# Top-p attention: the threshold from three evaluations by secant steps, and a window of 24 values

**Trace summary.** The page is one execution under the profiler, slowest core; times in us unless marked ns, Lnnn a source line. Parts: engine busy times, 40 slices in busy tenths (PEclk is TensorE's granted clock), DMA queues, the critical chain, the costliest instruction groups (busy, mean ns, idle before and its releaser), DMA issues.

```text
span 1371.5 us, 12064 instructions
## 1 busy us (share of the span) xinstructions
PE 848.2 (62%) x3816; PEld 525.8 (38%) x3816; DVE 1046.4 (76%) x2078; ACT 591.6 (43%) x672; POOL 40.0 (3%) x57
## 2 busy tenths in 40 slices
PE   2679867929994999843245371648423617174798
PEld 1223455415442444431044260636202516163754
DVE  7789997075777566749999999992899999999620
ACT  3600011025855655524646565523545656551510
POOL 0000000004700000000000000000000000000000
PEclk9989988967997899975578595879755958667899
DMA  6855200083022121110000000000000000020711
GB/s 237 307 222 210 82 0 32 0 332 158 1 88 108 64 92 57 65 62 0 0 1 1 0 1 1 1 1 4 0 0 0 1 1 1 0 92 31 275 63 31
DMA packets 18824, 90.01 MB, mean 66 GB/s; under 512 B 2544, under 2 KB 7888, under 8 KB 8400
## 3 DMA queue, kind: packets, MB, share of 16 engines
q1 hardware_dynamic: 18768, 89.34, 17.1%
HBM read 71.51 MB, written 17.83 MB: 65 GB/s over the span
## 4 chain that ended last, share of the span: by engine, by line
DVE 58%; PE 23%; ACT 6%; issue 5%; DVEq 4%; DMA 4%; SPq 0%; ACTq 0%
DVE matrix_parts L1389 13%; DVE matrix_parts L1479 6%; DVE matrix_parts L1466 5%; DVE matrix_parts L1311 4%; PE ps L830 4%; PE ps L1007 4%; DVE matrix_parts L1530 4%; PE ps L637 3%; DVE s L1150 3%; PE ps L894 2%; DVE matrix_parts L1154 2%; DMA arena<-in_adj 2%; DVE arena L1104 2%; PE ps L779 1%; PE ps L884 1%
## 5 line engine op out<-in xcount | busy, mean ns | idle before, releaser
L884 PE MATMUL ps<-ident,matrix_parts 128*128 128x128 f32 x512 | 81.7, 328 | 238.2 <-DVE matrix_parts L1530 177.8
L1389 DVE SCALAR_TENSOR_TENSOR matrix_parts<-matrix_parts 128x2048 f16<-128x2048 f32 x78 | 179.3, 2349 | 2.2
L884 PEld LDWEIGHTS ps<-ident,matrix_parts 128*128 128x128 f32 x512 | 73.6, 172 | 255.6 <-issue 135.8
L527 ACT ACTIVATE matrix_parts<-ps 128x2048 f32<-128x2048 f32 x32 | 60.1, 1877 | 168.7 <-PE ps L884 168.6
L865 PE MATMUL ps<-s 64*128 64x512 f32 x256 | 80.1, 756 | 81.2 <-ACT matrix_parts L518 75.7
L545 ACT ACTIVATE matrix_parts<-matrix_parts 128x2048 f16<-128x2048 f32 x50 | 100.1, 2001 | 56.6 <-DVE matrix_parts L1378 33.2
L402 ACT ACTIVATE arena<-ps 128x512 f32<-128x512 f32 (+3 forms) x24 | 22.5, 953 | 191.3 <-PE ps L680 93.3
L518 ACT ACTIVATE matrix_parts<-ps,matrix_parts 128x2048 f32<-128x2048 f32 x32 | 62.9, 1966 | 88.0 <-DVE matrix_parts L1311 87.4
L637 PE MATMUL ps<-matrix_parts,s 128*128 (+1 forms) x372 | 88.0, 395 | 20.4 <-DVE matrix_parts L1154 15.5
L547 ACT ACTIVATE matrix_parts<-matrix_parts 128x2048 f16<-128x2048 f32 x50 | 99.4, 1987 | 0.0
L1311 DVE TENSOR_REDUCE matrix_parts<-ps 128x1 f32<-128x2048 f32 x32 | 72.9, 2287 | 32.8 <-PE ps L865 32.6
(11 more groups left out here) (297 smaller groups left out, 1564.8 us busy)
## 6 DMA issues: line engine op xcount, KB each, us to landing
arena<-in_adj SPq DMA_DIRECT2D x32, 1024.0 KB, 4.8
matrix_parts<-in_adjT SPq DMA_DIRECT2D x16, 1024.0 KB, 7.2
matrix_parts<-layer_weights SPq DMA_DIRECT2D x16, 1024.0 KB, 5.0
layer_weights<-arena SPq DMA_DIRECT2D x11, 1024.0 KB, 3.8
layer_weights<-zb SPq DMA_DIRECT2D x5, 1024.0 KB, 3.8
arena<-in_W SPq DMA_DIRECT2D x1, 1024.0 KB, 4.8
out<-zb SPq DMA_DIRECT2D x4, 256.0 KB, 2.8
pb<-in_W_inT SPq DMA_DIRECT2D x2, 128.0 KB, 5.2
```

Of the source, the lines that this page charges most:

```text
L884: mm = nc.tensor.transpose(ps[:, o:o + P], ebuf[:, g % 2, u, j * P:(j + 1) * P], ident[:, :])
L1389: v.scalar_tensor_tensor(out=unread[u], in0=e, scalar=cand_f[p][:, u:u + 1], in1=e, op0=ALU.is_gt, op1=ALU.mult, accum_out=mass[p][:, u:u ...
```

**Old kernel.**

| what | value |
|---|---|
| median of three runs | 1372.83 us (1371.75 to 1374.1) |
| profiled execution: its own time, its span | 1373.62 us, 1371.5 us |
| busy share of the span | VectorE 76%, TensorE 62%, ScalarE 43% |
| chain that ended last | VectorE 58%, TensorE 23%, ScalarE 6% |
| largest lines of that chain | L1389 (evaluations) 13%, L1479 (MAX8) 6%, L1466 (elements below) 5%, L1311 (row maxima) 4%, L1530 (mask) 4% |
| granted TensorE clock, mean | 0.822 |
| applications of the cut (L1530) | 32, one for each tile and step |

**Task.**

```python
q = X @ W1.T @ W2.T
k = X @ W3.T
probs = softmax(q @ k.T / TAU, axis=-1)             # 2048 x 2048
idx = argsort(-probs, axis=-1)
sp = take_along_axis(probs, idx, axis=-1)
cs = cumsum(sp, axis=-1)
keep_sorted = cs - sp < TOP_P                       # TOP_P = 0.9
mask = zeros(probs.shape, bool).at[rows, idx].set(keep_sorted)
A = probs * mask
A = A / maximum(A.sum(-1, keepdims=True), 1e-12)
# for n in range(2):  Xa = A @ Xa,  Z = Z + Xf @ U1[n].T + Xa @ U2[n].T
```

**Modification.**

`EVALS` goes from 4 to 3. The evaluations sum the elements at or below the candidate, and `update` makes a secant step on logarithms (with a slope from the number of elements below in the first step) instead of narrowing a bracket. In group 0 the first evaluation is shared: VectorE does sum and count for tiles 0 and 1 (`evaluate_first`), ScalarE Relu and Sign for tiles 2 and 3. The window grows from 16 to 24 values by a second round of `match_replace` and `max`. The row maximum of a next group's fourth tile moves behind the rounds, with `begin` of that group one tile later. The diff, cut:

```diff
-EVALS = 4
+EVALS = 3
-WIN = 16
+WIN = 24
...
+        def rounds(g):
+            return EVALS - (EARLY if g else 1)
...
-                    for k in range(EVALS - early(g)):
-                        evaluate(g, k + early(g))
-                        if g == 0:
-                            exps(1, k)
-                            continue
-                        mixed(g - 1, k)
-                        turned(g - 1, k + 1)
+                    for i in range(GRP - 1):
+                        if i < rounds(g):
+                            evaluate(g, EVALS - rounds(g) + i)
+                        if g >= 1:
+                            mixed(g - 1, i)
+                            turned(g - 1, i + 1)
                         if g + 1 < NG:
-                            exps(g + 1, k + 1)
+                            exps(g + 1, i + 1)
...
-            def update(p, to, last=False):
-                bd, cd = bound[p], cand[p]
-                ...
+            def update(st, p, k):
+                lo, to, t = low[p], low_goal[p], cand_f[p]
+                v.tensor_tensor(num, to, lo, ALU.subtract)
+                v.tensor_tensor(den, to, lo, ALU.add)
+                if k:
+                    v.tensor_tensor(both_q, lo, low_last[p], ALU.subtract)
+                    v.tensor_tensor(part, lo, low_last[p], ALU.add)
+                dve.drain()
+                v.reciprocal(inv_b, den)
+                if k:
+                    v.tensor_tensor(both_q, both_q, move[p], ALU.mult)
+                    v.tensor_tensor(part, part, move[p], ALU.mult)
+                    dve.drain()
+                    v.tensor_scalar(both_q, both_q, TINY, None, ALU.max)
+                    v.tensor_tensor(part, part, move[p], ALU.mult)
+                    v.tensor_tensor(num, num, inv_b, ALU.mult)
+                    dve.drain()
+                v.reciprocal(inv_a, both_q)
+                dve.drain()
+                v.tensor_tensor(part, part if k else lo, inv_a, ALU.mult)
+                if k == 0:
+                    v.tensor_tensor(num, num, inv_b, ALU.mult)
+                dve.drain()
+                if k:
+                    v.scalar_tensor_tensor(out=part, in0=slope[p], scalar=SLOPE_MAX[st][k], in1=part,
+                                           op0=ALU.mult, op1=ALU.min)
+                    dve.drain()
+                    v.scalar_tensor_tensor(out=slope[p], in0=slope[p], scalar=SLOPE_MIN[st][k], in1=part,
+                                           op0=ALU.mult, op1=ALU.max)
+                else:
+                    v.tensor_scalar(slope[p], part, -2.0 / CURVE[st], 1.0 / CURVE[st], ALU.mult, ALU.add)
+                    v.tensor_copy(low_last[p], lo)
+                dve.drain()
+                v.tensor_tensor(move[p], num, slope[p], ALU.mult)
+                if k:
+                    v.tensor_copy(low_last[p], lo)
+                dve.drain()
+                v.tensor_scalar(move[p], move[p], STEP_MAX, -STEP_MAX, ALU.min, ALU.max)
+                dve.drain()
+                v.tensor_scalar(den, move[p], -1.0, 1.0, ALU.mult, ALU.add)
+                v.scalar_tensor_tensor(out=num, in0=move[p], scalar=1.0, in1=t, op0=ALU.add, op1=ALU.mult)
+                dve.drain()
+                v.reciprocal(inv_b, den)
+                dve.drain()
+                ins = v.tensor_tensor(t, num, inv_b, ALU.mult)
+                if k < EVALS - 1:
+                    ins.then_inc(sg("candidate"), 1)
+                dve.drain()
+                if k < EVALS - 1:
+                    aim(st, p, k + 1)
...
+            def low_sum(g, u):
+                e = ebuf[:, g % 2, u, :]
+                v.scalar_tensor_tensor(out=unread[u], in0=e, scalar=cand_f[g % 2][:, u:u + 1], in1=e,
+                                       op0=ALU.is_le, op1=ALU.mult, accum_out=low[g % 2][:, u:u + 1])
+
+            def evaluate_first(st):
+                for u in range(HEAD):                                     # HEAD = 2
+                    low_sum(0, u)
+                for u in range(HEAD):
+                    e = ebuf[:, 0, u, :]
+                    v.scalar_tensor_tensor(out=unread[HEAD + u], in0=e, scalar=cand_f[0][:, u:u + 1], in1=e,
+                                           op0=ALU.is_le, op1=ALU.is_gt, accum_out=part[:, u:u + 1])
+                row_max(st, 1, 0)
+                ...
+                scalar_lows(0, range(HEAD, GRP))
+                update(st, 0, 0)
...
                 for u in range(GRP):
                     if u + 1 < GRP:
                         low_part(u + 1)
-                    if u == 0 and g + 1 < NG:
+                    if g + 1 < NG and u < GRP - 1 - rounds(g):
+                        row_max(st, g + 1, rounds(g) + 1 + u)
+                    if g + 1 < NG and u == GRP - 1 - rounds(g):
                         begin(st, g + 1)
...
-                for u in range(GRP):
-                    v.match_replace(seg_left[:, u, :], window[:, u, 1:9],
-                                    seg_top[:, u, :, :].rearrange("p s c -> p (s c)"), 0.0)
-                dve.drain()
-                for u in range(GRP):
-                    v.max(window[:, u, 9:WIN + 1], seg_left[:, u, :])
-                dve.drain()
+                for i in range(2):
+                    for u in range(GRP):
+                        held = seg_left[0][:, u, :] if i else seg_top[:, u, :, :].rearrange("p s c -> p (s c)")
+                        v.match_replace(seg_left[i][:, u, :], window[:, u, 8 * i + 1:8 * i + 9], held, 0.0)
+                    dve.drain()
+                    for u in range(GRP):
+                        v.max(window[:, u, 8 * i + 9:8 * i + 17], seg_left[i][:, u, :])
+                    dve.drain()
```

More of the change, by code:

```diff
@@ L37 @@
 R_MIN = 1e-15
-ONE_BITS = float(0x3F800000)
 OCTAVE = float(1 << 23)
-LO_SHIFT = -14.41 * OCTAVE
 START_SLOPE = (0.1815, 1.0103)
 START_AT = (96.0667 * OCTAVE, -13.6112 * OCTAVE)
-LO_MASS, HI_MASS = 0.2, 0.4
-AIM, LAST_AIM = 6.0, 8.0
+LOW_SHARE = 0.10001
+AIMS = ((6.0, 6.0, 8.0), (2.0, 8.0, 9.0))
+CURVE = (0.6, 0.7)
+SLOPE_MIN, SLOPE_MAX = ((None, 0.7, 0.5), (None, 0.7, 0.5)), ((None, 1.5, 1.2), (None, 1.2, 1.1))
+STEP_MAX = 0.9
+TINY = 1e-30
+HEAD = 2
 def gnn_kernel(nc, t, out):
@@ L164, in gnn_kernel @@
         target = [small(GRP) for _ in range(2)]
[L166 to L173, removed]
+        cand_f = [small(GRP) for _ in range(2)]
+        low, low_last, mass = ([small(GRP) for _ in range(2)] for _ in range(3))
+        low_all, low_goal, slope, move = ([small(GRP) for _ in range(2)] for _ in range(4))
+        both_q, num, den, inv_a, inv_b, part, t1, t3 = (small(GRP) for _ in range(8))
         verdict = small(2, GRP)
         seg_top = small(GRP, SEG, 8)
-        seg_left = small(GRP, SEG * 8)
+        seg_left = [small(GRP, SEG * 8) for _ in range(2)]
         window = small(GRP, WIN + 1)
@@ L183, in gnn_kernel @@
         act_relu, act_sign = small(GRP), small(GRP)
-        goal = [small(GRP) for _ in range(2)]
-        act_goal = [small(GRP) for _ in range(2)]
-        inv_width, zbits = small(GRP), small(GRP)
+        zbits, zstart = small(GRP), small(GRP)
         unread_relu, unread_sign = (small(N // 2).bitcast(F16) for _ in range(2))
@@ L226, in gnn_kernel, with early_sums @@
         DONE = N - GRP * P
-        def early(g):
-            return EARLY if g else 0
+        def rounds(g):
+            return EVALS - (EARLY if g else 1)
+        def early_sums(g):
+            return 2 * GRP * EARLY if g else 2 * (GRP - HEAD)
         def sums_before(st, g):
-            def sums(groups):
-                return sum(2 * (EVALS - early(i)) for i in range(groups)) + 2 * GRP * EARLY * (min(groups, NG - 1))
-            return st * sums(NG) + sums(g)
+            group = [early_sums(i) + 2 * rounds(i) for i in range(NG)]
+            return st * sum(group) + sum(group[:g]) + early_sums(g)
         def slot_uses(s):
@@ L550, in evaluate_early @@
                 def evaluate_early(g, k):
-                    done = sums_before(st, g) - 2 * GRP * (EARLY - k)
+                    tiles = range(GRP) if g else range(HEAD, GRP)
+                    done = sums_before(st, g) - 2 * GRP * (EARLY - k) if g else sums_before(st, 0) - 2 * (GRP - HEAD)
                     act.wait_ge(sg("candidate"), (st * NG + g) * EVALS + k + 1)
-                    for u in range(GRP):
-                        if u:
-                            act.wait_ge(sg("act_sums"), done + 2 * u)
+                    for i, u in enumerate(tiles):
+                        if i:
+                            act.wait_ge(sg("act_sums"), done + 2 * i)
                         relu_and_sign(g, u)
@@ L561, in _ @@
                 for g in range(NG):
-                    if g >= 1:
+                    if g == 0:
+                        evaluate_early(0, 0)
+                        exps(1, 0)
+                    else:
                         turned(g - 1, 0)
@@ L1312, in row_max, with aim @@
```

(102 more changed lines are left out.)

**After the run.** Run time went down by 2.3%.

| | before | after |
|---|---|---|
| median of four runs | 1372.29 us (1370.32 to 1374.1) | 1340.74 us (1340.51 to 1341.05) |
| ratio | | 0.9771, 95% interval 0.9757 to 0.9784 |
| profiled execution: its own time, its span | 1373.62, 1371.5 us | 1340.51, 1338.4 us |
| busy VectorE, TensorE, ScalarE | 1046.4, 848.2, 591.6 us | 1012.0, 849.5, 567.8 us |
| granted TensorE clock | 0.822 | 0.822 |

Two views of the kernel after show the evaluation passes: the page's part 5 (columns as in the earlier trace rows), with the row maxima and the mask beside them, and the groups of VectorE between 590 and 1250 us, for the four passes that count instead of sum.

The account below looks back on a forecast made before the run. The prediction took VectorE's instruction stream in the attention to set the end. Its terms, -50 + 7 + 1 - 4 + 15 = -31 us, gave 1342 us, 8 times in 10 between 1333 and 1350.

Parts of the forecast that it names:

- VectorE sets the end, and its stream counts one to one: In the attention: whatever VectorE's instruction stream gains or loses reaches the end nearly one to one; passes idle only 2.2 us.
- Passes, -50 us: VectorE's evaluation passes: 22 fewer over both steps, following each other at 2.28 us, -50 us.
- Updates, +7 us: Small dependent instructions between evaluations: 32 x 2.62 = 84 us before, 8 x 3.2 + 16 x 4.1 = 91 us now.
- Two small terms, +1 and -4 us: Group 0's first evaluation adds two levels in each step, +1 us; shorter group start, -0.5 us x 8 = -4 us.
- Window, +15 us: Merging: second match and maximum 0.95 + 0.60 us, scan and compares over 24 values 0.3 us more; 1.9 x 8 = +15 us.
- Search alone, -46 us: VectorE's searches without the window term: the forecast's -50, +7, +1 and -4 us, together -46 us.
- ScalarE and TensorE keep up: A round of about 13 us outlasts their work on one tile; the moved row maximum gets about 9 us for its logits.
- late start of a group's early sums on ScalarE: Smaller risk: a group's later start leaves ScalarE's 16 us of early sums on the path, a few us per group.
- The way to the other side: A secant step misses the window; one group bisects, 160 passes, at least 365 us, about 1710 us; slower had chance 0.05.

**Why the prediction was right.**

The main cause: the search for the threshold runs on VectorE almost without a pause, 56 evaluation passes remain of 78, and the 22 that fell out at 2.27 us each (50 us) outweigh the dearer steps (+7.5 us in the traces) and the wider window (+14.8 us when put alone on the old search). The kernel went from 1372.29 to 1340.74 us, a ratio of 0.9771 (0.9757 to 0.9784). Forecast were 1342 us, in a range from 1333 to 1350.

- **VectorE sets the end, and its stream counts one to one.** It did in this change: the two searches of the profiled executions took 619.0 us before and 587.0 after, 32.0 us less where the sum gave 31, and the rest of the span moved by 1.1 us. The evaluation passes waited 2.2 us before and not at all after.
- **Passes, -50 us.** The traces have 52 + 4 passes after and 78 before, 2.27 us from start to start. With one pass of three left out of each of 16 rounds of the changed kernel, 30.4 of 36.3 us arrived in the searches; the whole kernel went from 1340.74 to 1314.97 us. The Trainium skill, "VectorE: DVE Perf Modes", section "The TRN2 errata — SBUF-src ops pay a fixed extra latency per instruction", gives (N + 151) / 0.96 ns for an fp32 `tensor_tensor`, 2291 ns for 2048 elements; the trace has 2.29 us for such an addition and 2.35 us for the pass with its accumulated sum, whose successor starts after 2.27 us.
- **Updates, +7 us.** The step was forecast at 3.2 us after the first evaluation and 4.1 us after the others, at 0.29 us for each dependent level. In group 0 of the first step it took 3.10, and 4.36 (with a gap of 0.34 in issue) and 4.01 us. All of them together took 92.0 us after (24) and 84.5 before (32), so +7.5 us. Instructions that depend on each other start 0.24 us apart and those that do not 0.08 us, each being 0.16 us long. On the distance of 0.08 us the Trainium skill, "VectorE: DVE Perf Modes", section "Two Vector instructions with no wait between them", says that an instruction is held back until the earlier ones are finished only when its operands start in another quadrant of the partitions than those of the instructions before it, or when the one in front takes a scalar from another quadrant than its tensor; the trace agrees, with 0.08 us between starts in one quadrant.
- **Two small terms, +1 and -4 us.** The shared first evaluation was to cost 1 us in all for its two more levels; they took 0.32 us in the first step. The start of a group was forecast 0.5 us shorter by estimate; for the first group it took 0.98 us instead of 1.50, and with the same for all eight groups that is 4 us.
- **Window, +15 us.** The merging takes 8.19 us a group instead of 6.26, which is 1.93 us, and 1.9 were forecast. With the wider window put alone on the old search, the searches took 14.8 us more for eight groups (the whole kernel 1392.8 us against 1373.96).
- **Search alone, -46 us.** The terms without the window sum to -46 us; the changed kernel against the old search with the same window of 24 values gave -46.9 us in the searches.
- **ScalarE and TensorE keep up.** They did, and each row maximum that moved behind the rounds found its logits ready. The feared late start of a group's early sums on ScalarE cost nothing: for the third group of the first step ScalarE ended them at 761.0 us, and VectorE came for them at 775.13 without waiting. But the margin at the moved row maxima was thin, 0.6 to 3.9 us. The forecast had allowed about 9 us for their logits without saying how long these take, so that they came in time was in part luck. One pass fewer per round gave back 5.9 of 36.3 us within the searches, with six waits for logits of up to 2.09 us.
- **The way to the other side.** It was forecast that a miss of the window would cost at least 365 us for a group, about 1710 us in all. The way exists and is next door, and its price was set too low: 160 passes of 2.28 us were counted, and what stands around them was left without a price. The new search with 16 values took 6926.08 us, all eight groups bisecting, 700 us each; the old search with three evaluations and 24 values took 4816.05 us, five groups bisecting, 701 us each. A halving lasts 4.01 us from pass to pass, of which 2.35 is the pass. None of this touched the measured outcome, since no group of the changed kernel bisects. The chance of 0.05 for it was a guess: no row of the trace before tells how near the new steps land.

**What to carry to other kernels.**

Where one engine runs without idle time, write a change as a list of its instructions, price passes by their distance from start to start and chains of small ones by the number of dependent levels, and add up; here that met the searches within 1.0 us. Two halves of a change can be worth only what they are together: the dearer step and the wider window each cost time, and with the evaluation dropped, the kernel without the dearer step sent five groups of eight, and the one without the wider window all eight, into a fallback of 700 us each (aims chosen anew for those two were not tried). After such a gain look again at who is next: here the logits came 0.6 to 7 us ahead of their use in the rounds and behind them, and the next cut of 2.27 us per round was already partly given back.

**What the runs showed of the hardware.**

- A loop of one pass of 2.35 us and six small instructions of one element takes 4.01 us on VectorE: the predicated copies with a one-element operand last 0.21 to 0.22 us against 0.15 to 0.16 us for a compare, instructions that follow a dependence stand another 0.17 us in issue, and the loop's return 0.34 us.
- With a shorter round on VectorE a chain on TensorE was slower once: after 3.60 us of idle TensorE, 16 transposes ran at a granted clock of 0.50 and took 3.65 us, where after 1.84 us of idle they ran at 1.00 and took 1.94 us.
- The part of the program ahead of the attention, the same code in all four kernels, ended at 617.3 to 622.9 us in the profiled executions. So the profiled executions of two kernels can differ by 5 us where their code is the same, and what causes it stays open. In the kernel with the largest of these times, the old search with the wide window, the mean granted clock was lower in all four runs (0.809 to 0.813, against 0.820 to 0.826 in seven runs of the kernel before).
